# The mixture's tile plan and zero rows moved into the block before it

## The diff under test

The plan's buffers, its sixteen steps and the sixteen stores of zero rows are taken out of `mixture` and put into `gated_ffn`: the zero tile is set on VectorE ahead of the last `place`, the plan runs behind it, and SyncE stores the zero rows behind its last store of `x3`. Four results of the plan live in memory that outlasts the block. In `mixture` the order of SyncE's loads is now two weight parts, the identity, three tiles, bias table. Two weight parts (`SHARED`) are split by three engines, not four; GpSimd loads and splits the rest. Waits for the plan and for the zero rows are gone from `mixture`, and VectorE waits for the bias table ahead of its first use.

```diff
 # gated_ffn, SyncE
         load_rep(0, 0)
+        for dst, src in ((steps[:], d["tile_steps"]), (slot_tile[:], d["slot_tile"]), (start[:], d["region_start"])):
+            sp.dma_start(dst, src.partition_broadcast(P)).then_inc(s["plan_in"], 16)
...
         store_x3(TILES - 1, 1)
+        sp.wait_ge(s["zero_set"], 1)
+        for e in range(EXPERTS):
+            sp.dma_start(d["sorted_h"][EXPERTS * REGION + e * P:EXPERTS * REGION + (e + 1) * P], zero).then_inc(s["zeroed"], 16)
+        sp.wait_ge(s["plan_done"], 1)
+        for e in range(EXPERTS):
+            row = sp.value_load(end_row[0:1, e:e + 1], min_val=e * REGION, max_val=e * REGION + TOKENS)
+            sp.dma_start(d["sorted_h"][bass.ds(row, P)], zero).then_inc(s["zeroed"], 16)
+        sp.wait_ge(s["zeroed"], 2 * EXPERTS * 16)
         sp.wait_ge(s["x3_stored"], TILES * 16)
         for choice in range(2):
             sp.wait_ge(s[f"scattered{choice}"], TILES * 16)
 # gated_ffn, VectorE
         choose(BATCH - 1)
+        dve.wait_ge(s["g_full"], TILES)
+        nc.vector.memset(zero, 0.0).then_inc(s["zero_set"], 1)
         place(BATCH - 1, (BATCH - 1) % 2)
+        dve.wait_ge(s["next_done"], BATCH)
+        nc.vector.tensor_copy(end_row[:], next_row[:]).then_inc(s["plan_done"], 1)
+        dve.wait_ge(s["plan_in"], 48)
+        dve.wait_ge(s["placed"], BATCH)
+        dve.wait_ge(s["turned"], 2 * TILES)
+        plan(nc.vector.tensor_tensor(region_rows[:], next_row[:], start[:], ALU.subtract))
...
+        dve.wait_ge(s["plan_done"], 4)
 # mixture
-    SHARED = 4
+    SHARED = 2
 # mixture, SyncE
-        for dst, src in ((ident[:], d["ident"]), (steps[:], d["tile_steps"].partition_broadcast(P)),
-                         (slot_tile[:], d["slot_tile"].partition_broadcast(P)), (start[:], d["region_start"].partition_broadcast(P))):
-            sp.dma_start(dst, src).then_inc(s["const_in"], 16)
...
-        load_part(0)
-        load_part(1)
-        sp.wait_ge(s["zero_set"], 1)
...
-        sp.dma_start(bias[:], d["expert_b"].rearrange("e n -> (e n)").partition_broadcast(P)
-                     .rearrange("p (e n) -> p e n", e=EXPERTS)).then_inc(s["bias_in"], 16)
-        load_part(2)
-        load_part(3)
-        sp.wait_ge(s["zeroed"], 2 * EXPERTS * 16)
-        sp.wait_ge(s["plan_done"], 3)
+        for c in range(SHARED):
+            sp.dma_start(stage[c % 2][:], parts[c][0]).then_inc(part_in[c], 16)
+        sp.dma_start(ident[:], d["ident"]).then_inc(s["const_in"], 16)
...
         for j in range(3):
             load(j, j, 0)
+        sp.dma_start(bias[:], d["expert_b"].rearrange("e n -> (e n)").partition_broadcast(P)
+                     .rearrange("p (e n) -> p e n", e=EXPERTS)).then_inc(s["bias_in"], 16)
 # mixture, GpSimd
-        nc.gpsimd.memset(zero, 0.0).then_inc(s["zero_set"], 1)
 # mixture, VectorE
-        dve.wait_ge(s["const_in"], 64)
...
-        dve.wait_ge(s["bias_in"], 16)
-        dve.wait_ge(s["zeroed"], 2 * EXPERTS * 16)
         x_low(0, 0)
 
         def step(j, t, g, edge):
             if edge is None or edge < SLOT_TILES - 1:
                 x_low(j + 1, (t + 1) % 4)
+            if edge == 1:
+                dve.wait_ge(s["bias_in"], 16)
             if edge != 0:
                 add_bias(j - 1, (t - 1) % 4)
 # mixture, TensorE
-        pe.wait_ge(s["const_in"], 64)
-        pe.wait_ge(s["plan_done"], 4)
-        pe.wait_ge(s["zeroed"], 2 * EXPERTS * 16)
+        pe.wait_ge(s["const_in"], 16)
         turn_x(0, 0, 0)
```

More of the change, by code:

```diff
@@ L1895, in gated_ffn @@
     next_row = d["next_row"]
+    steps = m.sb("f_steps", [P, TILES])
+    slot_tile = m.sb("f_slot_tile", [P, SLOT_TILES])
+    start = m.sb("f_start", [P, EXPERTS])
+    region_rows = m.sb("f_region_rows", [P, EXPERTS])
+    ntiles = m.sb("f_ntiles", [P, EXPERTS])
+    end_tile = m.sb("f_end_tile", [P, EXPERTS])
+    skip_rows = m.sb("f_skip", [P, EXPERTS])
+    end_row = m.sb("f_end_row", [P, EXPERTS], I32)
+    tile_f = m.sb("f_tile_f", [P, 2, SLOT_TILES])
+    tile_expert, tile_needs, tile_row, y_row = (d[n] for n in ("tile_expert", "tile_needs", "tile_row", "y_row"))
+    over = square[:, 0:EXPERTS * TILES].rearrange("p (e j) -> p e j", e=EXPERTS)
+    wide_of = lambda buffer: buffer[:].rearrange("p a n -> p (a n)")[:, 0:EXPERTS * SLOT_TILES].rearrange(
+        "p (j e) -> p j e", e=EXPERTS)
+    past, jumps = wide_of(acts), wide_of(silu)
+    zero = g[:]
     gate_ps = [m.ps(f"f_gate{i}", [P, DM]) for i in range(2)]
@@ L1907, in gated_ffn @@
         "x3_stored", "h_full", "h_hi_done", "h_lo_done", "logit_full", "logit_read", "vec", "both_done", "before_full",
-        "placed", "placed_now", "rows_done", "next_done", "scattered0", "scattered1", "scatters_seen", "rw_in")}
+        "placed", "placed_now", "rows_done", "next_done", "scattered0", "scattered1", "scatters_seen", "rw_in", "plan_in", "plan", "plan_done", "zero_set", "zeroed")}
     rows = lambda name: d[name].rearrange("(i p) n -> i p n", p=P)
@@ L1913, in gated_ffn @@
     VEC = 12
+    PLAN = 16
     AHEAD = 2
@@ L2254, in _, with plan @@
         choose(BATCH - 1)
+        dve.wait_ge(s["g_full"], TILES)
+        nc.vector.memset(zero, 0.0).then_inc(s["zero_set"], 1)
         place(BATCH - 1, (BATCH - 1) % 2)
+        steps_done = 0
+        def plan(instruction):
+            nonlocal steps_done
+            steps_done += 1
+            instruction.then_inc(s["plan"], 1)
+            dve.wait_ge(s["plan"], steps_done)
+        wide = lambda ap, n: ap.rearrange("p (e j) -> p e j", j=1).broadcast_to([P, EXPERTS, n])
+        per_tile = lambda ap: ap.rearrange("p (j e) -> p j e", j=1).broadcast_to([P, SLOT_TILES, EXPERTS])
@@ new lines, in _ @@
+        dve.wait_ge(s["next_done"], BATCH)
[4 more added lines that the diff above has]
+        plan(nc.vector.tensor_tensor(region_rows[:], next_row[:], start[:], ALU.subtract))
+        plan(nc.vector.tensor_tensor(over, wide(region_rows[:], TILES),
+                                     steps[:].rearrange("p (e j) -> p e j", e=1).broadcast_to([P, EXPERTS, TILES]), ALU.is_gt))
@@ new lines, in _ @@
+        plan(nc.vector.tensor_reduce(ntiles[:], over, AX.X, ALU.add))
+        plan(nc.vector.memset(skip_rows[:], 1.0))
+        plan(nc.vector.tensor_tensor_scan(end_tile[:], skip_rows[:], ntiles[:], 0.0, ALU.mult, ALU.add))
+        plan(nc.vector.tensor_scalar(skip_rows[:], ntiles[:], -float(P), float(REGION), ALU.mult, ALU.add))
+        chosen = d["slots"][:].rearrange("p t c -> p (t c)")
+        region_past = past[:, 0:2 * TILES]
+        of_token = lambda ap: ap.rearrange("p (j e) -> p j e", j=1).broadcast_to([P, 2 * TILES, EXPERTS])
@@ new lines, in _ @@
+        plan(nc.vector.tensor_scalar(region_rows[:], start[:], float(REGION), None, ALU.add))
+        plan(nc.vector.tensor_tensor(region_past, chosen.rearrange("p (j e) -> p j e", e=1).broadcast_to([P, 2 * TILES, EXPERTS]),
+                                     of_token(region_rows[:]), ALU.is_ge))
+        plan(nc.vector.tensor_tensor(region_past, region_past, of_token(skip_rows[:]), ALU.mult))
+        plan(nc.vector.tensor_reduce(y_row[:], region_past, AX.X, ALU.add))
+        plan(nc.vector.tensor_tensor(y_row[:], chosen, y_row[:], ALU.subtract))
@@ new lines, in _ @@
+        plan(nc.vector.tensor_tensor(past, slot_tile[:].rearrange("p (j e) -> p j e", e=1).broadcast_to([P, SLOT_TILES, EXPERTS]),
+                                     per_tile(end_tile[:]), ALU.is_ge))
+        plan(nc.vector.tensor_tensor(jumps, past, per_tile(skip_rows[:]), ALU.mult))
+        plan(nc.vector.tensor_reduce(tile_f[:, 0], past, AX.X, ALU.add))
+        plan(nc.vector.tensor_reduce(tile_f[:, 1], jumps, AX.X, ALU.add))
+        plan(nc.vector.scalar_tensor_tensor(out=tile_f[:, 1], in0=slot_tile[:], scalar=float(P), in1=tile_f[:, 1],
+                                            op0=ALU.mult, op1=ALU.add))
@@ L2257, in _ @@
+        assert steps_done == PLAN
+        nc.vector.tensor_copy(tile_row[:], tile_f[:, 1]).then_inc(s["plan_done"], 1)
+        nc.vector.tensor_scalar(tile_expert[:], tile_f[:, 0], float(EXPERTS - 1), None, ALU.min).then_inc(s["plan_done"], 1)
+        nc.vector.tensor_scalar(tile_needs[:], tile_f[:, 0], 1.0, float(EXPERTS), ALU.add, ALU.min).then_inc(s["plan_done"], 1)
+        dve.wait_ge(s["plan_done"], 4)
     @block.tensor
@@ L2415, in mixture @@
     slots_now = m.sb("m_slots", [P, TT, 2], I32)
-    y_row = m.sb("m_y_row", [P, TILES * 2])
     comb = m.sb("m_comb", [P, 2, DM])
[L2418 to L2421, removed]
     turn_ps = [m.ps(f"m_turn{i}", [P, KT, P]) for i in range(2)]
@@ L2424, in mixture @@
     s = {n: m.sem("m_" + n) for n in (
-        "pause", "pause_pool", "pause_sp", "pause_pe", "const_in", "bias_in", "zero_set", "zeroed", "plan", "plan_done", "exp_done",
+        "pause", "pause_pool", "pause_sp", "pause_pe", "const_in", "bias_in", "exp_done",
         "gates_done", "x_in0", "x_in1", "turned", "x_hi_done", "x_lo_done", "e_full", "biased", "gelu_done", "y_stored",
```

(22 more changed lines are left out.)

## The program it belongs to

```python
# network of layer 1 (its output, normed and modulated, is h)
down = einsum('bsi,oi->bso', silu(gate) * value, w_down)
x = x + ga * (residual + down)
h = layernorm(x) * (1 + cb) + sb
# mixture: 8 experts, 2 for each token
router_logits = einsum('bsh,he->bse', h, router_w) + router_b
top_k_probs, top_k_indices = top_k(softmax(router_logits), 2)
top_k_probs = top_k_probs / sum(top_k_probs)
expert_out = gelu(einsum('bsh,ehd->ebsd', h, expert_w) + expert_b)
combined = einsum('bse,ebsd->bsd', gates, expert_out)
x = x + gb * (einsum('bsd,df->bsf', combined, out_w) + out_b)
```

## Where the time went without the edit

| what | value |
|---|---|
| time, median of 3 runs | 3154.42 us (3152.91 to 3155.86) |
| profiled execution, its own time | 3159.36 us |
| span of the profiled execution | 3157.6 us |
| PE, DVE, ACT, POOL busy | 85%, 66%, 52%, 51% of the span |
| mean granted clock of TensorE, of full speed | 0.927 |

### Its profile

The page is one execution under the profiler, slowest core; times in us unless marked ns, Lnnn a source line. Parts: engine busy times, 40 slices in busy tenths (PEclk is TensorE's granted clock), DMA queues, the critical chain, the costliest instruction groups (busy, mean ns, idle before and its releaser), DMA issues. The chain is left out here.

```text
span 3157.6 us, 58678 instructions
## 1 busy us (share of the span) xinstructions
PE 2698.2 (85%) x18432; PEld 2175.3 (69%) x18433; DVE 2070.4 (66%) x3405; ACT 1638.0 (52%) x4184; POOL 1599.8 (51%) x1473
## 2 busy tenths in 40 slices
PE   5788888888859757999989998699999999289978
PEld 1677777777847416777767777488888888278856
DVE  2798897988955557888888887344444444234455
ACT  1878887888734205888878888311111111033322
POOL 0699998999966534555555554211212121370053
PEclk7899999999979858999999998899999999599989
DMA  3122122212233511111111110321222121565477
GB/s 124 55 84 65 60 82 82 71 53 70 75 107 120 193 28 54 48 48 49 54 49 48 62 41 15 129 63 46 77 78 71 67 77 47 196 206 165 159 237 227
DMA packets 144297, 282.87 MB, mean 90 GB/s; under 512 B 19650, under 2 KB 21186, under 8 KB 143884
## 3 DMA queue, kind: packets, MB, share of 16 engines
q1 hardware_dynamic: 131764, 238.48, 23.2%
q0 software_dynamic: 12256, 40.90, 4.0%
HBM read 188.77 MB, written 90.55 MB: 88 GB/s over the span
## 5 line engine op out<-in xcount | busy, mean ns | idle before, releaser
L352 POOL TENSOR_TENSOR state_out<-state,c_row 128x512 f32<-128x512 f32 x512 | 656.9, 1317 | 68.8 <-DVE state L523 46.1
L523 DVE TENSOR_TENSOR_SCAN state<-decay,drive_ps 128x512 f32<-128x512 f32 x512 | 599.7, 1205 | 89.3 <-PE drive_ps L650 65.5
L1400 POOL TENSOR_TENSOR a_prob<-a_prob,a_inv 128x512 f32<-128x512 f32 x256 | 291.8, 1140 | 299.0 <-DVE a_inv L1597 299.0
L1473 ACT ACTIVATE a_prob<-a_prob,a_top 128x128 f32<-128x128 f32 x1024 | 397.2, 394 | 69.9 <-DVE a_top L1583 68.7
L437 ACT ACTIVATE decay<-delta,a_neg 128x512 f32<-128x512 f32 x512 | 355.3, 715 | 80.1 <-DVE state L523 79.6
L661 PE MATMUL y_ps<-ssm_ident,state_out 128*128 128x128 f32 x2048 | 318.7, 282 | 50.3 <-POOL state_out L352 40.5
L661 PEld LDWEIGHTS y_ps<-ssm_ident,state_out 128*128 128x128 f32 x2048 | 237.5, 144 | 110.0 <-POOL state_out L352 89.5
L2068 ACT CAST f_a_hi<-f_turned 128x512 fp32r<-128x512 f32 x64 | 34.5, 589 | 379.0 <-PE f_turned L2288 379.0
L431 ACT ACTIVATE u_times_b<-delta_xT,bT 128x512 f32<-128x512 f32 x320 | 228.1, 713 | 5.9 <-PE drive_ps L652 5.8
L652 PE MATMUL drive_ps<-ssm_ident,u_times_b 128*128 128x128 f32 x1280 | 202.4, 284 | 24.9 <-ACT u_times_b L431 13.3
L650 PE MATMUL drive_ps<-diag_b,delta_xT 128*128 128x128 f32 x1536 | 206.5, 278 | 7.2 <-issue 4.3
(11 more groups left out here) (362 smaller groups left out, 6765.7 us busy)
## 6 DMA issues: line engine op xcount, KB each, us to landing
c_row<-scratch_c_rows SPq DMA_DIRECT2D x128, 256.0 KB, 3.2
m_x<-scratch_sorted_h SPq DMA_DIRECT2D x72, 256.0 KB, 2.7
scratch_sorted_y<-m_y SPq DMA_DIRECT2D x72, 256.0 KB, 2.3
x_in<-in_x_rows SPq DMA_DIRECT2D x8, 1024.0 KB, 5.8
x_res<-in_x_rows SPq DMA_DIRECT2D x8, 1024.0 KB, 6.5
scratch_x<-x_res SPq DMA_DIRECT2D x8, 1024.0 KB, 5.5
b_x<-scratch_x SPq DMA_DIRECT2D x8, 1024.0 KB, 7.4
scratch_z<-b_z SPq DMA_DIRECT2D x8, 1024.0 KB, 5.2
```

Source lines behind the costliest of these rows:

```text
L352: nc.gpsimd.tensor_tensor(out_n[:, i % RING], state[:, i % RING], c_row[:, n % 4], ALU.mult).then_inc(s["out_done"], 1)
L523: nc.vector.tensor_tensor_scan(state[:, slot], decay[:, slot], drive_ps[bank_of(i)][:], 0.0, ALU.mult, ALU.add).then_inc(s["scan_done"], 1)
L1400: nc.gpsimd.tensor_tensor(prob[:, i], prob[:, i], inv[:, i].rearrange("p (a k) -> p a k", k=1).broadcast_to([P, 4, P]), ALU.mult).then_inc ...
L1473: last = nc.scalar.activation(prob[:, i, k], prob[:, i, k], ACT.Exp, scale=-1.0, bias=top[:, i, k:k + 1], accum_out=sums[:, i, k:k + 1])
```

## Measured

The edit saved 0.67% of the run time.

The changed kernel takes 3135.74 us (median of four runs, 3132.39 to 3137.20) against 3154.35 us before. The ratio is 0.9933 with a 95% interval of 0.9922 to 0.9945, which is 17 to 25 us less; the two medians lie 18.6 us apart. The profiled execution took 3135.05 us, with a span of 3133.1 us and a mean granted clock of 0.931.

The account below looks back on a forecast made before the run. The prediction took the mixture's front, where TensorE idles, to lie on the path, with TensorE setting the tiles' pace afterwards. 25 - 3 - 3 = 19 us less gave 3135 us, range 3127 to 3145.

Parts of the forecast that it names:

- The gap: Mixture's front, TensorE idle: weights asked for at once, first expert product at about 12 us into the block instead of 37.
- What the gap was made of: Mixture's front: plan, 4 MB of zero rows and bias table taken out of it, for a gain of 25 us.
- The plan costs nothing where it went: Network's block, behind the router's counts: the plan runs on VectorE while GpSimd issues the last scatters, at no cost.
- The end of the network's block: Eight zero stores with register loads, about 1.2 us apart, beside the last scatters: the block ends 3 us later.
- What comes back: Mixture's tiles: GpSimd splits fourteen expert parts, not twelve; about 12 us more overlap adds three stalls, some 3 us.
- The slower outcome: Block's end 15 us later, bias load holding weights and tiles 8 us, stalls doubling for 8: about 3160 us; slower, chance 0.03.
- The sum of 19 us: Whole kernel: 25 us from the gap, less 3 for the block's end and 3 for added stalls; about 3135 us.

## Review

### Why the time came out as predicted, and where a step missed

The main cause of the gain is that the idle front of the mixture got shorter. TensorE's first expert product came 54.50 us after the router's counts were final and comes 30.25 us after them now, 24.25 us less. With plan and zero rows moved and nothing else changed, 16.5 us of this were there. A few us come back while the tiles go through, and the time fell by 17 to 25 us.

**The gap.** The prediction put the first product at about 12 us into the mixture instead of 37, by asking for weights and tiles at once and keeping the 5.2 us from a tile's turn to its product. It is 11.48 us instead of 37.04, with 5.28 us from turn (2727.34) to product (2732.62). The size was right. The first cast came at 3.9 us and the first turn at 6.2, where about 6 and 7 were put.

**What the gap was made of.** The prediction gave all of it to the plan, the zero rows and the bias table, and counted the step from four weight parts split by three engines to two only as a cost. This step missed. Of the 25.6 us by which the first product moved up in the mixture, the plan and the zero rows gave 17.7: moved together and with nothing else changed, they brought it to 19.33 us into the block. There SyncE still waited 4.9 and 2.0 us for the buffers of the third and fourth shared part, with the bias table ahead of the tiles too. Without these two parts, but with the bias table still ahead of the tiles, it came at 14.90 us, so the parts gave 4.4 us; the bias table behind the tiles gave the last 3.4, which the timed runs can't tell from nothing. What the two parts cost depends on where they are loaded. With all of the change but four shared parts, these now loaded behind the bias table, the first product came at 23.71 us, 12.2 later than in the changed kernel, because ScalarE had to round them, at 2742.03 and 2743.40, ahead of the first tile, which had been turned at 2731.99. That kernel ran at 0.9963 (0.9950 to 0.9977) of the time before, the whole change at 0.9933 (0.9922 to 0.9945). So giving these parts to GpSimd pays for more than it costs.

**The plan costs nothing where it went.** This held but for half a microsecond. The plan runs from 2702.96 to 2711.16 beside GpSimd's scatters of the token rows, whose last is issued at 2712.99. Of the eight kernels that were run, each of the five with the plan there had one scatter that took 1.45 or 1.46 us to issue instead of 0.96, behind the counts, and none of the three others had; with the plan alone moved the next block began 17.99 us after the counts instead of 17.46. Moved alone it also gained nothing that the runs can show, with a ratio of 0.9999 (0.9989 to 1.0009): the tiles' loads stood behind SyncE's sixteen zero stores, the bias table and two weight parts and were issued only 20 us into the block. The plan matters once the stores are gone: with the zero rows alone moved, SyncE waited 14.3 us for VectorE's split of a weight part, which stood behind the plan. So with the loads in their old order plan and zero rows have to go together: up to the first product 1.2 and 7.1 us alone, 16.5 us together.

**The end of the network's block.** Put 3 us later, because the eight stores with an address from a register would be issued until after the scatters and land a few us later. Their issue came as put: they took 9.96 us and ended at 2713.89, 11.5 us behind the counts, beside the last scatter's 2713.95. The block's end moved by only 1.3 us (18.77 instead of 17.46 us from the counts), so the term was more than twice too large. The plan's 0.5 us are in it; the zero rows alone cost 0.8 (18.23 us), and with them the scatters, which the block's end waits for, took a median of 4.2 us to land instead of 2.7 (4.0 in the changed kernel).

**What comes back.** Put at 3 us, as three more stalls of 1 us from 12 us more of GpSimd's weight work beside the tiles. GpSimd finished its parts 76.6 us after the first product instead of 64.1, TensorE's stalls went from eight and 8.4 us to ten and 10.6 us, and the stretch from first product to last turned tile from 238.70 to 241.55 us. In the five of the eight kernels in which GpSimd alone splits twelve expert parts this stretch took 233.8 to 239.2 us, in the three with fourteen 240.0 to 241.6. So something does come back, but by single traces that differ by 5 us among themselves its size is not shown. What in GpSimd's stream stalls TensorE was not isolated. VectorE's additions to the output buffer waited for stores there (18.6 us in ten waits up to 2825 us in the kernel before, 3.7 us in five from then to 2990), and the stores landed in a median of 4.2 us beside GpSimd's weight loads and 2.2 us behind them. That stores and weight loads share the DMA engines is likely the cause, but only argued.

**The rivals and the sum.** The slower outcome had stores and scatters delaying the block's end by 15 us, the bias table holding tiles and weights by 8 and the stalls doubling for 8. The block's end cost 1.3 us, the stalls grew by 2.2, and the bias table held the first product by 3.4 us even when put ahead of the tiles. The sum of 19 us had three errors, all to the same side: the gap fell by 25.6 instead of 25, the block's end cost 1.3 instead of 3, and 2.85 came back instead of 3. So the profile has 21.4 us up to the last turned tile. That the two medians differ by 18.6, so close to 19, is partly luck: the timed runs, 17 to 25 us, don't tell 19 from 21.4.

### What to carry to other kernels

An idle front is a stack of waits, and a profile shows only the one that ends last: list everything that stands in an in-order queue ahead of the first useful instruction, on each engine, before pricing one piece of it. Pieces that hide one another can be worth little alone and much more when moved together (here, up to the first product, 1.2 and 7.1 us against 16.5). Work that only looks like help, as two more weight parts on an engine that must also round the first tile, belongs in that list.

### What the runs showed of the hardware

One step of the plan shows two engines getting in each other's way. The timeline of the kernel before, where GpSimd splits a weight part meanwhile:

```profile
2732.40 2.33 POOL L2559 TENSOR_TENSOR ex_lo<-moe_stage,ex_hi 128x1024 fp32r<-128x1024 f32 x1 [9.84 <-ACT ex_hi L2598]
2732.74 2.07 DVE L2673 TENSOR_TENSOR m_y_row<-slots,m_y_row 128x64 f32<-128x64 f32 x1
```

VectorE's subtraction of 64 columns took 2.07 us and ended at 2734.81, just behind GpSimd's instruction at 2734.73; in the changed kernel, beside a scatter only (2706.66 to 2707.62), the same step took 0.23 us. The reduction ahead of it, which has one input, kept its 0.69 us though GpSimd had begun. The Trainium skill states in "SBUF — State Buffer", section "Who interferes with whom": "A DVE instruction with two SBUF inputs contends with a GpSimd instruction that reads SBUF", and not with one that only writes it. These rows agree: the slow step has two inputs, and it ends with GpSimd's instruction. In two more kernels with the plan in the mixture the same step met the same GpSimd instruction and took 2.15 and 2.07 us.

A store whose address SyncE first loads into a register costs the queue more than a plain one: eight of them took 9.96 us against 4.46 us for eight with fixed addresses, in the same block of the changed kernel. The difference was smallest with the plan alone moved, 8.37 against 6.16 us.
